# Halves of h made in row layout and turned in half precision, with constant products on TensorE and splits of the weights moved

## The edit

- h is computed as before, in rows. Its high half (a half-precision copy on ACT) and its low half (a subtraction on DVE) are now made in rows, both are turned on TensorE with a half-precision identity, six transposes for three, and copied out by ACT (high) and DVE (low).
- TensorE's order in a tile is first half of up(t), turn of h(t - 1), second half of up(t), down(t - 1). The gate function starts after the first half.
- `keep_clock` adds products of constants on TensorE, into banks that are overwritten after that, in all rounds and ahead of the expert tiles.
- The high split of weight 0 moves on ACT from round 0 to round 1, that of weight 1 from round 4 to round 2. The low splits move on DVE from rounds 1 and 5 to pieces in rounds 4 and 5. Two maxima of weights move to another place in round 1.
- Weight 1 gets a staging space of its own, and the loads of weights 2 and 3 change places.

```diff
@@ -183,6 +183,8 @@
         xT = [m.rearrange("p (k m) -> p k m", m=P) for m in turned]
         gate_s = wsc_bc[:, 0:H]
         h = csc_bc[:, 0:HP]
+        h_rows = [first_space[:, WU - HP // 2:WU].bitcast(F16), in_tile_space[:, TOPK * NTOK * NT:TOPK * NTOK * NT + HP]]
+        ident_h = csc_bc[:, HP:HP + P // 2].bitcast(F16)
         h_hi = s_bc[:, :].bitcast(F16)[:, 0:HP].rearrange("p (k m) -> p k m", k=KH)
         h_lo = s_bc[:, :].bitcast(F16)[:, HP:2 * HP].rearrange("p (k m) -> p k m", k=KH)
...
@@ -229,7 +231,8 @@
         PIECES = [(0, HALF), (HALF, WE)]
-        own_stage = {3: [w_lo[:, 4, :].bitcast(F32), w_hi[:, 5, :].bitcast(F32)],
+        own_stage = {1: [w_lo[:, 3, :].bitcast(F32), w_lo[:, 4, :].bitcast(F32)],
+                     3: [w_lo[:, 4, :].bitcast(F32), w_hi[:, 5, :].bitcast(F32)],
                      4: [w_hi[:, 7, :].bitcast(F32), w_lo[:, 7, :].bitcast(F32)],
                      6: [w_stage6[0][:, :], w_stage6[1][:, :]],
                      7: [w_hi[:, 6, :].bitcast(F32), w_lo[:, 6, :].bitcast(F32)]}
...
@@ -248,6 +251,7 @@
         def load_w(eng, e):
             if e == 3:
                 eng.wait_ge(s["a_s"], T * B)
+                eng.wait_ge(s["wlo_s"], split_no(1, 1))
             elif e == 4:
                 eng.wait_ge(s["x_out_s"], 16 * B)
                 eng.wait_ge(s["router"], B)
...
@@ -333,8 +337,8 @@
             wait(sp, "zero_s", 1)
             sp.dma_start(rows[TRASH:TRASH + P, :], zeros).then_inc(s["init_s"], 16)
+            load_w(sp, 2)
             load_w(sp, 3)
-            load_w(sp, 2)
             wait(sp, "xn2_s", T * B)
             sp.dma_start(xn2_rows[(B - 1) * S:B * S, :].rearrange("(t p) d -> p t d", p=P), xn2).then_inc(s["xn2_out_s"], 16)
...
@@ -706,17 +710,22 @@
                               pY[0][:, 0:T * E].rearrange("p (t e) -> p t e", t=T)).then_inc(s["score_s"], 1)
             for r in range(B + 2):
+                if r == B + 1:
+                    split_low_piece(1, 0)
                 second_a_scale(r - 2)
                 second_c_scale(r - 2)
                 first_row_scale(r - 1)
                 first_weight_scale(r - 1)
+                if r == 1:
+                    second_weight_max(0)
+                    first_weight_max(1)
+                if r == B:
+                    split_low_piece(0, 0)
+                if r == B + 1:
+                    split_low_piece(1, 1)
                 first_stats(r)
                 if r < 2:
                     first_norm(r, range(T))
-                if r == 1:
-                    split_low(0)
-                if r == B + 1:
-                    split_low(1)
                 second_out(r - 2, 0)
                 second_out(r - 2, 1)
                 second_out(r - 2, 2)
...
@@ -724,13 +733,16 @@
                 second_out(r - 2, 3)
                 second_stats(r - 2, range(1, T))
                 second_norm(r - 2)
-                first_weight_max(r)
+                if r != 1:
+                    first_weight_max(r)
                 if r > 1:
                     first_norm(r, range(2))
                 first_gate(r - 1, 0)
                 if r > 1:
                     first_norm(r, range(2, 3))
                 first_gate(r - 1, 1)
+                if r == B:
+                    split_low_piece(0, 1)
                 first_out(r - 1, 0)
                 if r > 1:
                     first_norm(r, range(3, T))
...
@@ -748,7 +760,8 @@
                 first_ratio(r)
                 if r == 0:
                     first_smooth(0)
-                second_weight_max(r)
+                else:
+                    second_weight_max(r)
                 if r == B + 1:
                     wait(v, "r_shift_s", B)
                     split_low(2)
...
@@ -758,8 +771,11 @@
             v.wait_ge(s["cscbc_s"], B)
-            v.memset(h[:, H:HP], 0.0).then_inc(s["h_pad_s"], 1)
+            v.wait_ge(s["wscbc_s"], B)
+            for half_h in h_rows:
+                v.memset(half_h[:, H:HP], 0.0).then_inc(s["h_pad_s"], 1)
             v.wait_ge(s["consts_a"], N_CONST)
+            v.tensor_copy(ident_h, ident[:, :]).then_inc(s["h_pad_s"], 1)
             v.wait_ge(s["score_s"], B)
             n_rt = [0]
...
@@ -847,16 +863,24 @@
                 v.tensor_tensor(x_parts[j][:, D:2 * D], xg[:, j, :], x_parts[j][:, 0:D], ALU.subtract
                                 ).then_inc(s["x_lo_s"], 1)
+            def low_h(t):
+                v.wait_ge(s["pTt"], t + 1)
+                wait(v, "down", t)
+                v.tensor_copy(h_lo[:, :, :].rearrange("p k m -> p (k m)"), pB[1][:, :].bitcast(F16)[:, 0:HP]).then_inc(s["h_lo_s"], 1)
+
             def tile(t, j, more=True):
+                if not (isinstance(t, int) and t == 0):
+                    low_h(t - 1)
                 v.wait_ge(s["gate_s_s"], t + 1)
-                wait(v, "pTt", t)
+                v.wait_ge(s["up"], t + 1)
+                wait(v, "hr_lo_s", t)
                 v.scalar_tensor_tensor(out=h[:, 0:H], in0=pH[1][:, 0:H], scalar=1.0 / WSCALE, in1=gate_s[:, :],
                                        op0=ALU.mult, op1=ALU.mult).then_inc(s["h_ready"], 1)
                 if more:
                     low_x(t + XG, j)
-                v.wait_ge(s["h_hi_s"], t + 1)
-                v.tensor_tensor(h_lo[:, :, :].rearrange("p k m -> p (k m)"), pB[0][:, 0:HP],
-                                h_hi[:, :, :].rearrange("p k m -> p (k m)"), ALU.subtract).then_inc(s["h_lo_s"], 1)
+                v.wait_ge(s["hr_hi_s"], t + 1)
+                wait(v, "pTt", t)
+                v.tensor_tensor(h_rows[1][:, 0:H], h[:, 0:H], h_rows[0][:, 0:H], ALU.subtract).then_inc(s["hr_lo_s"], 1)
                 if isinstance(t, int) and t in LOW_AFTER:
                     split_low_piece(*LOW_AFTER[t])
...
@@ -894,7 +919,7 @@
                     act.wait_ge(wl_own[e][n], 16)
                 else:
                     act.wait_ge(wl[n], 16 * (SHARED.index(e) + 1))
-                if e in STAGED_THERE and e != 4:
+                if e in STAGED_THERE and e not in (3, 4):
                     act.wait_ge(s["wlo_s"], split_no(STAGED_THERE[e], 1 if e == 5 else 0))
                 act.activation(piece(w_hi, e, n), stage_of(e)[n], ACT.Copy, scale=WSCALE).then_inc(s["whi_s"], 1)
...
@@ -1083,14 +1108,14 @@
                 first_silu(r - 1, 3)
                 second_rows(r - 2, 2)
                 second_rows(r - 2, 3)
-                if r == B:
+                if r == 1:
+                    split_high(0)
+                if r == 2:
                     split_high(1)
                 second_scale(r - 1)
                 second_broadcast(r - 1)
                 first_scale_x(r, range(KD))
                 first_broadcast(r)
-                if r == 0:
-                    split_high(0)
             split_high(3)
...
@@ -1106,13 +1131,20 @@
                 act.activation(x_parts[j][:, 0:D], xg[:, j, :], ACT.Copy).then_inc(s["x_hi_s"], 1)
             def gate(t):
-                act.wait_ge(s["up"], t + 1)
+                act.wait_ge(s["up0"], t + 1)
                 wait(act, "h_ready", t)
                 act.activation(gate_s[:, :], pH[0][:, 0:H], ACT.Silu, scale=1.0 / WSCALE).then_inc(s["gate_s_s"], 1)
+            def high_rows(t):
+                act.wait_ge(s["h_ready"], t + 1)
+                wait(act, "pTt", t)
+                act.activation(h_rows[0][:, 0:H], h[:, 0:H], ACT.Copy).then_inc(s["hr_hi_s"], 1)
+
             def high_h(t):
                 act.wait_ge(s["pTt"], t + 1)
-                act.activation(h_hi[:, :, :].rearrange("p k m -> p (k m)"), pB[0][:, 0:HP], ACT.Copy).then_inc(s["h_hi_s"], 1)
+                wait(act, "down", t)
+                act.activation(h_hi[:, :, :].rearrange("p k m -> p (k m)"), pB[0][:, :].bitcast(F16)[:, 0:HP],
+                               ACT.Copy).then_inc(s["h_hi_s"], 1)
             def weigh(t, j, free):
                 act.wait_ge(s["down"], t + 1)
...
@@ -1125,17 +1157,18 @@
             split_high(5)
             gate(0)
             high_x(XG, 0, 1)
-            high_h(0)
+            high_rows(0)
             act.wait_ge(s["idx_s"], 3)
             def turn(i):
                 for j in range(1, XG + 1):
                     t = i * XG + j
                     gate(t)
+                    high_h(t - 1)
                     if not isinstance(t, int) or t + XG < NT:
                         high_x(t + XG, j % XG, i + j // XG + 1)
+                    high_rows(t)
                     weigh(t - 1, j - 1, i * 16 if not isinstance(i, int) or i else None)
-                    high_h(t)
                     if isinstance(t, int) and t in HIGH_AFTER:
                         split_high_piece(*HIGH_AFTER[t])
...
@@ -1146,10 +1179,12 @@
                 turn(i)
             for t in range(turns * XG + 1, NT):
                 gate(t)
+                high_h(t - 1)
                 if t + XG < NT:
                     high_x(t + XG, t % XG, t // XG + 1)
+                high_rows(t)
```

(90 more changed lines are left out.)

## The program it belongs to

```python
def reference(x, fside, ctx, g_xattn, g_ffn, Wg, W1, W2, W3):   # x: 4 x 512 x 512, float32
    # _smooth_quant_linear(x, w), int8 by rows after a scale by columns:
    #   s = sqrt(max|x| by column / max|w| by column); xs = x / s; ws = w * s
    #   x_q, w_q = rounded to -127..127 by a scale for each row; return x_q @ w_q.T * x_scale * w_scale.T
    # _L0_xattn_ref: h = _smooth_quant_linear(x, fside); gate, up = split(h)
    #   return _smooth_quant_linear(silu(gate) * up, ctx), for each of the 4 batches
    x = x + tanh(g_xattn[0]) * _L0_xattn_ref(_layernorm(x), fside, ctx)
    # _L0_ffn_ref: the 2 best of 8 experts for each row, softmax of their scores, then for each expert e
    #   h = silu(x @ W1[e].T) * (x @ W2[e].T)        352 wide
    #   y = y + w[..., e:e + 1] * (h @ W3[e].T)
    x = x + tanh(g_ffn[0]) * _L0_ffn_ref(_layernorm(x), Wg, W1, W2, W3)
    return x
```

## The kernel as it stood

| | before |
|---|---|
| median of 3 runs | 484.75 us (482.78 to 486.15) |
| the profiled execution: its time, its span | 483.79 us, 482.0 us |
| TensorE busy | 365.1 us, 76% |
| DVE busy | 257.2 us, 53% |
| ACT busy | 227.1 us, 47% |
| GpSimd busy | 185.0 us, 38% |
| chain that ended last | PE 51%, DVE 17%, ACT 8%, issue 7%, DMA 7%, POOL 7% |

### Its profile

The page is one execution under the profiler, slowest core; times in us unless marked ns, Lnnn a source line. Parts: engine busy times, 40 slices in busy tenths (PEclk is TensorE's granted clock), DMA queues, the critical chain, the costliest instruction groups (busy, mean ns, idle before and its releaser), DMA issues.

```text
span 482.0 us, 7683 instructions
## 1 busy us (share of the span) xinstructions
PE 365.1 (76%) x2197; PEld 245.4 (51%) x2206; DVE 257.2 (53%) x483; ACT 227.1 (47%) x378; POOL 185.0 (38%) x200
## 2 busy tenths in 40 slices
PE   0634586958859655413998699999999999999992
PEld 0532474944845534401564365555655655655660
DVE  4569888898875585498766332222222322322210
ACT  1285397497498777415356233333333333333221
POOL 2320345255265232017055444444444444444222
PEclk9759779799798875555999899999999999999998
DMA  7764546864512955947766668777778777778733
GB/s 263 308 269 152 208 176 211 344 241 148 203 44 88 347 220 193 376 161 143 83 87 128 109 110 136 130 128 131 130 126 135 125 130 133 126 129 132 116 45 44
DMA packets 60646, 78.42 MB, mean 163 GB/s; under 512 B 43665, under 2 KB 43665, under 8 KB 56657
## 3 DMA queue, kind: packets, MB, share of 16 engines
q1 hardware_dynamic: 47904, 48.13, 35.1%
q0 software_dynamic: 8736, 20.45, 25.2%
q10 hardware_dynamic: 3984, 9.57, 5.2%
HBM read 49.04 MB, written 18.87 MB: 141 GB/s over the span
## 4 chain that ended last, share of the span: by engine, by line
PE 51%; DVE 17%; ACT 8%; issue 7%; DMA 7%; POOL 7%; SPq 0%; POOLq 0%; ACTq 0%; DVEq 0%
PE pH L1367 27%; PE pY L1384 14%; POOL w_hi L429 3%; DVE w_lo L505 3%; DMA w_stage<-wexp 2%; PE pB L1375 2%; ACT w_lo L1043 2%; DMA xn<-xn_rows,turn_ix 2%; PE pY L1298 2%; PE pB L1161 2%; DVE x_st L518 1%; POOL w_lo L421 1%; DMA x_in<-x_t 1%; ACT xn L926 1%; DVE ws_max L587 1%
## 5 line engine op out<-in xcount | busy, mean ns | idle before, releaser
L1367 PE MATMUL pH<-w_hi,a 128*128 x416 | 100.9, 322 | 17.6 <-DMA a<-first_space 10.7
L1384 PE MATMUL pY<-w_hi,first_space 128*128 x234 | 76.0, 379 | 2.8 <-DVE first_space L858 2.8
L853 DVE SCALAR_TENSOR_TENSOR first_space<-pH,first_space 128x352 f32<-128x352 f32 x39 | 20.4, 524 | 99.9 <-ACT first_space L1111 99.9
L1111 ACT ACTIVATE first_space<-pH 128x352 f32<-128x352 f32 x39 | 18.1, 464 | 111.7 <-PE pH L1367 108.0
L1367 PE MATMUL pH<-w_lo,a 128*128 x208 | 66.9, 322 | 0.0
L464 POOL DMA_INDIRECT rows<-x_in,turn_ix x33 | 56.7, 1718 | 18.3 <-issue 18.3
L1367 PEld LDWEIGHTS pH<-w_hi,a 128*128 128x128 f16 x416 | 41.7, 100 | 42.5 <-issue 21.1
L858 DVE TENSOR_TENSOR first_space<-pB,first_space 128x384 f16<-128x384 f32 x39 | 21.8, 558 | 52.8 <-ACT first_space L1115 52.8
L1367 PE MATMUL pH<-w_hi,xn 128*128 x208 | 48.7, 313 | 0.3 <-issue 0.3
L1121 ACT ACTIVATE x_in<-pY,y_tmp 128x512 f32<-128x512 f32 x39 | 26.8, 687 | 40.4 <-PE pY L1384 40.2
L1384 PE MATMUL pY<-w_lo,first_space 128*128 x117 | 44.3, 379 | 0.0
(11 more groups left out here) (205 smaller groups left out, 729.2 us busy)
## 6 DMA issues: line engine op xcount, KB each, us to landing
w_stage<-wexp SPq DMA_DIRECT2D x10, 1088.0 KB, 8.2
w_hi<-w_turned SPq DMA_DIRECT2D x4, 1024.0 KB, 6.0
w_hi<-w_t SPq DMA_DIRECT2D x4, 1024.0 KB, 5.7
w_hi<-x_t SPq DMA_DIRECT2D x4, 1024.0 KB, 8.4
rows<-w_hi ACTq DMA_DIRECT2D x4, 1024.0 KB, 5.7
x_in<-x_t SPq DMA_DIRECT2D x3, 1024.0 KB, 7.6
xn_rows<-w_lo ACTq DMA_DIRECT2D x3, 1024.0 KB, 12.7
w_lo<-wexp SPq DMA_DIRECT2D x2, 1088.0 KB, 8.2
```

What stands on the lines that cost most here:

```text
L853: v.scalar_tensor_tensor(out=h[:, 0:H], in0=pH[1][:, 0:H], scalar=1.0 / WSCALE, in1=gate_s[:, :], op0=ALU.mult, op1=ALU.mult).then_inc(s[" ...
L1111: act.activation(gate_s[:, :], pH[0][:, 0:H], ACT.Silu, scale=1.0 / WSCALE).then_inc(s["gate_s_s"], 1)
L1367: last = pe.matmul(pH[part][:, 0:H], xT[j][:, half + k, :], weights(ws, e, lo, lo + H), start=(k == 0 and m == 0), stop=(k == KD - 1 and m ...
L1384: last = pe.matmul(pY[0][:, :], hs[:, k, :], weights(ws, e, lo, lo + D), start=(k == 0 and m == 0), stop=(k == KH - 1 and m == 2))
```

## Timing with the edit

The edit saved 4.9% of the run time.

The changed kernel takes 460.97 us (median of 4 runs, 460.53 to 461.13); the kernel before takes 484.94 us (4 runs). The ratio is 0.9509, with an interval of 0.9474 to 0.9543. The profiled execution has a span of 459.0 us, against 482.0 us before.

A forecast was written before the change was run, and what follows sets the result against it. The prediction took a chain across DVE, ACT, GpSimd and TensorE to bound the rounds, and TensorE the expert loop. It summed 484.75 - 9.5 - 7 - 1.5 = 466.75 us, and predicted 467 us, between 457 and 476.

The forecast's parts named there:

- Round 1, 9.5 us forecast for the moved splits and maxima: Round 1: weight 0's splits and a maximum leave the chain, 8.9 us; c's maximum no longer delays row scales; 9.5 in all.
- The clock, 7 us forecast for the constant products: Rounds and router products: constant products keep TensorE's clock up; faster router products and transposes give 7 us together.
- The clock's own part: Router products on the chain, ahead of the tiles: 6.64 us should fall to about half at the higher clock.
- The transposes, put at 4 of the 7 us: Transposes of rounds 1 to 5: another 4 us back, after what constant products cost where they overrun.
- The loop gives nothing, within 3 us.: Expert loop: TensorE's train of 3.6, 1.94 and 0.33 us stays; six half-precision transposes cost about what three float32 ones did.
- the longer path of h: Expert tiles: rounding and subtraction of h rows, 1.7 us, should hide behind TensorE's 3.7 us of other products.
- The first tile, 1.5 us less.: First expert tile: its up product starts ahead of h, which saves 1.5 us.

The follow-up runs named there:

- the moves alone: The changed kernel, new tile part included, with all constant products left out, against the changed kernel: 471.89 us.

## Looking back

### Why the time fell, and where the prediction was right and wrong

The kernel went from 484.94 to 460.97 us. The main cause is not one thing but three, measured by taking the change apart: the new tile part alone brings 9.0 us (476.05 us, against 485.02 us of the kernel before beside it), and the moved splits with the constant products bring another 15.1 us together, of which each alone has 4.2 and 4.1 us (the runs behind the second spread over 5 us). The forecast was 467 us between 457 and 476. The total lies in that range, 6 us under its middle, but its sum of 9.5 + 7 + 0 + 1.5 us did not come about term by term: the first was 2.3 us too large, the loop, put at nothing, failed, the last had the wrong sign at the first tile and left out the next five, and moves and constant products only fit together. The moves and constant products were forecast at 16.5 us and gave 15.1, the tile part at 1.5 us and gave 9.0. That the total still lies in the range is in part luck, and in part the range's width of 19 us.

**Round 1, 9.5 us forecast for the moved splits and maxima.** The mechanism was right for DVE: its low split (4.67 us) and the maximum (2.21 us) left the chain between the norm and the gate products, and the last gate product of batch 0 (DVE's product of the up half with silu(gate)) starts at 40.98 instead of 48.21 us, 7.2 us earlier. With the moves put back it starts at 49.47. The size was 2.3 us too large. ACT's high split (2.02 us) left the chain too, but the norm behind it starts at 36.04 us now and started at 36.00 us before: DVE has the moved maxima and the row statistics first, and then the norm waits 1.12 us for GpSimd. What the forecast did not count is what the splits do where they went. Without the constant products, batch 3 takes 155.61 - 116.44 = 39.2 us (from the last gate product of the batch ahead to its own) with the moves and 159.69 - 123.57 = 36.1 us without them, 3.1 us more. Of that, 2.05 us is one GpSimd product of 128x4 elements that takes 2.25 instead of 0.20 us, since DVE's 2.41 us split began just before it; it is on the chain. The Trainium skill, SBUF — State Buffer, section "SBUF: two separate sides", says that DVE and GpSimd share a port pair that one of them holds for a whole instruction, also when DVE has two inputs in SBUF and GpSimd reads there. The trace agrees: the split reads two inputs, and the product ends 0.06 us behind it.

**The clock, 7 us forecast for the constant products.** They gave 10.9 us on top of the moves, and 4.1 us without them. The clock's own part was read rightly at the router products, which take 3.49 instead of 6.64 us, in a stretch with a clock of 0.98. With only the products of the last round and those ahead of the tiles kept, the kernel took 466.35 us, so these carry 5.5 of the 10.9 us; the traces have 5.0 us of it by the first table operation that all tiles wait for, and nothing more up to the first down product. The transposes, put at 4 of the 7 us, were not measured by themselves: the early products carry 5.4 us, but 2 and 1.7 us of them are the two effects told below. The Trainium skill, TensorE: Matmul & The Clock Gate, Part 1, says that the array stands at the lower of two clocks until it is kept busy. The trace agrees with that at these router products; but with the same constant products of the last round and the old tile part they took 6.64 us, at 0.50. The missed part is timing: with the early products as well, the GpSimd product starts at 143.12 us, 0.45 us ahead of DVE's split instead of 0.22 us behind it, and 2 us come back that are no clock at all. Another 1.7 us lies between the first and sixth down product (33.5 us with the moves alone, 31.8 after). TensorE waits about 2.35 us for a low split there in both. With the moves alone the granted clock then fell to 0.50, about 1 us behind the wait, and the first 12 products behind it took 2.83 instead of 1.96 us. The number of constant products does not decide that: the tile part alone, without any, took 31.8 us, and the kernel with the late ones took 33.5. Of the 6.8 us that moves and constant products are worth only together (5.6 in the traces), these are 2 and 1.7; the remaining 3 us were not told apart.

**"The loop gives nothing, within 3 us."** This step failed. It took the train as 3.6 + 1.94 + 0.33 us, one tile, and added no gap. Before, two tiles in three took about 5.9 us, but the third, at the loop's end, about 6.3: the last work ahead of the branch was three short transposes, and TensorE then stood idle. From the trace of the kernel before:

```profile
385.52 0.49 PE L1375 MATMUL pB<-ident,first_space 128*128 128x128 f32 x3
386.35 0.32 PE L1367 MATMUL pH<-w_hi,a 128*128 x1 [0.33 <-issue]
```

The next product starts 0.83 us after the first transpose, elsewhere 0.36 to 0.45 us. After the change the last work ahead of the branch is nine down products of 0.21 us each, the turn takes 0.33 us, and every tile takes 5.86 us: 187.4 us for 32 tiles instead of 192.7, so 5.3 us. The eight branches have about 3.5 us of that, the turns of the other tiles most of the rest. The old tile part in the new kernel brings 192.9 us back, and a float32 turn in the new place keeps 5.85 us a tile until the adds fell behind there. So the place of the turn did it. The half precision did not: six such transposes take 0.33 us, as the three in float32 do in the same place. That part was forecast rightly, and so was that the longer path of h would not be waited for: from 290 us on TensorE waits once, 0.9 us.

**"The first tile, 1.5 us less."** Wrong in sign for the first tile and blind to the next ones. The first down product comes 37.7 us after the first table operation, 36.5 us before the change: ACT's copy of the turned h now stands behind the second gate, which ACT begins only when DVE has made the last of the table, and DVE is in a 2.42 us split ahead of that. But the first to the sixth down product take 31.8 instead of 37.8 us, 6.0 us less, and with the tile part alone they do too (270.91 - 239.09). Of the 6.0 us, 3.8 are TensorE's waits (6.2 us before, 2.3 after), and 1.7 the clock: before, TensorE waited 3.95 us for a low split ahead of the sixth, the clock was at 0.50 from 271.1 to 274.5 us, and the up product took 5.43 us, where others of the same 24 matmuls took 3.75:

```profile
270.10 5.43 PE pH L1367 x24
```

These waits began with the first indirect add, which met a low split as well, so that the gather behind it was late; the chain of the kernel before:

```profile
240.95 0.58 issue
241.53 0.28 POOL rows L464
241.81 3.66 issue
245.47 8.74 DMA xn<-xn_rows,turn_ix
```

GpSimd's part of that add took 3.63 us, with DVE's split from 241.24 to 243.66 us, and ACT stood 4.3 us for the rows. In the new order DVE has no subtraction left to make behind the turn, so it starts its split 1.4 us after the down product starts instead of 3.7 us, and is through when the add comes: it took 1.64 us. What still meets the split is the small copy ahead of the add, which takes 0.64 instead of 0.18 us.

```profile
228.87 0.64 POOL L472 COPY turn_ix<-y_tmp 128x2 uint32 x1 [14.03 <-ACT x_in L1153]
229.67 1.64 POOL L468 DMA_INDIRECT rows<-x_in,turn_ix  x1 [0.16 <-issue]
231.62 1.02 POOL L464 DMA_INDIRECT xn<-xn_rows,turn_ix  x1 [0.31 <-issue]
```

It is the order that does this: with the old tile part in the new kernel the first add took 3.63 us again, and with h turned in float32 in the new place 1.64 us. What the row layout brings is not shown. The kernel without it took 465.27 us, and in its one trace, of a run of 474.49 us, these five tiles take 35.1 us, but 2.9 us of the difference are a fall of the clock ahead of the first down product. How much of the 6.0 us is the late add and how much the late gather's own 8.74 us was not tried.

### What to carry to other kernels

- Read a loop over its whole body and the branch, not over one tile: put the long products last ahead of the branch, and short work in the middle. Here that was 5.3 us of 193.
- A long DVE instruction with two inputs in SBUF can hold up GpSimd wherever the two meet, a tiny product or an indirect DMA alike: here 2.0 us each. When such instructions are moved "into slack", look at what GpSimd does on the chain at that time. Parts of a change that shift times by half a microsecond then do not add up; here 2 of the 6.8 us that two parts are worth only together come from it.
- Ask what will stand on the chain once an instruction is gone. ACT's 2.02 us split left it and the norm behind it began no sooner.
- Constant products pay where TensorE waits ahead of work on the chain, and leave a single stretch unsure: the same 42 of them in the last round left the router products at 3.49, 3.56 and 3.96 us in three kernels and at 6.64 us in a fourth.

### What the runs showed of the hardware that was not expected

- A GpSimd product of 128x4 elements: 0.20 us alone, 2.25 and 2.21 us when DVE's split of 128x2176 (two SBUF inputs, 2.4 us) had begun 0.2 to 0.3 us before it. Started ahead of the split, it took 0.20 us.
- An indirect add that took GpSimd 1.6 us took 3.63 us when the same kind of split had begun 0.29 us before it.
- TensorE idle at the end of a loop: 0.3 us in each of 8 turns behind three short transposes, none behind nine long products.
- Three float32 transposes of 128x128 and six in half precision: 0.33 us each set at the full clock, between the halves of an up product.
- After the same wait of about 2.35 us for a split the granted clock stayed at 1.00 in three kernels and fell to 0.50 about 1 us later in two.
